# The compressed keys' chain ahead of the last quarter of the queries, and their rows loaded once

**Trace summary.** One profiled execution on the slowest core, in us unless ns is written; L12 is line 12 of the kernel. 1 busy time (PEld: TensorE's weight loads), 2 busy tenths in 40 slices (PEclk: granted clock), 3 DMA queues, 4 the chain that ended last, 5 costly groups with the idle time before them and its releaser, 6 DMA issues. The chain is left out here.

```text
span 796.3 us, 19463 instructions; the slowest of 8 cores (791.0 to 796.3 us)
## 1 busy us (share of the span) xinstructions
PE 648.3 (81%) x6434; PEld 354.4 (45%) x6452; DVE 468.3 (59%) x944; ACT 377.9 (47%) x718; POOL 153.8 (19%) x407
## 2 busy tenths in 40 slices
PE   2981769988899889999899998885573799998667
PEld 2430445544556445564444443442532355453246
DVE  3473776687776987759787760101453977772042
ACT  1232023633654557546467777763241056666611
POOL 1045012324343223322122222422000000000000
PEclk9885555766999999999899999998876699999969
DMA  7767529231323224203022000003602202000000
GB/s 176 141 143 133 84 54 241 46 62 31 65 32 59 48 35 64 36 1 49 2 36 37 2 2 3 2 2 69 129 11 85 69 2 67 27 2 1 1 0 27
DMA packets 43625, 41.36 MB, mean 52 GB/s; under 512 B 11378, under 2 KB 38780, under 8 KB 42890
## 3 DMA queue, kind: packets, MB, share of 16 engines
q1 hardware_dynamic: 43466, 40.09, 24.9%
q0 software_dynamic: 64, 0.04, 0.1%
HBM read 29.19 MB, written 5.77 MB: 44 GB/s over the span
## 5 line engine op out<-in xcount | busy, mean ns | idle before, releaser
L1225 ACT ACTIVATE A_probs<-A_psum 128x512 f32<-128x512 f32 x384 | 216.1, 598 | 141.8 <-PE A_psum L1009 138.1
L1313 DVE TENSOR_REDUCE A_max<-A_psum 128x1 f32<-128x768 f32 (+6 forms) x172 | 175.7, 1044 | 49.6 <-PE A_psum L1009 48.9
L1009 PE MATMUL A_psum<-A_Q,A_K 114*128 114x512 bf16 x288 | 102.3, 397 | 9.4 <-ACT A_probs L1225 5.8
L1009 PE MATMUL A_psum<-A_K,A_Q 112*128 112x512 bf16 (+8 forms) x384 | 98.9, 353 | 10.6 <-DVE A_max L1313 7.9
L2512 DVE TENSOR_REDUCE B_max<-B_psum 128x1 f32<-128x512 f32 x128 | 80.8, 685 | 22.6 <-PE B_psum L2360 19.0
L2494 ACT ACTIVATE B_probs<-B_psum 128x512 f32<-128x512 f32 x128 | 71.9, 596 | 43.7 <-PE B_psum L2360 43.1
L1009 PE MATMUL A_psum<-A_probs,Vf 128*32 128x256 f32 (+1 forms) x1280 | 83.2, 380 | 3.7 <-POOL A_probs L1471 1.6
L1471 POOL TENSOR_SCALAR_AFFINE_SELECT A_probs<-A_probs 128x256 f32<-128x256 f32 (+1 forms) x96 | 49.0, 514 | 168.7 <-ACT A_probs L1225 165.3
L1009 PEld LDWEIGHTS A_psum<-A_probs,Vf 128*32 128x32 f32 x1280 | 35.8, 113 | 42.4 <-issue 30.0
L2360 PE MATMUL B_psum<-B_Kb,B_Q 128*128 128x512 bf16 (+3 forms) x118 | 43.2, 366 | 12.2 <-PEq L2005 10.2
L1009 PEld LDWEIGHTS A_psum<-A_K,A_Q 96*128 96x128 bf16 (+3 forms) x384 | 31.2, 103 | 49.3 <-issue 37.6
(11 more groups left out here) (294 smaller groups left out, 1010.7 us busy)
## 6 DMA issues: line engine op xcount, KB each, us to landing
qd<-p_split SPq DMA_DIRECT2D x8, 384.0 KB, 7.9
A_Q<-qd SPq DMA_DIRECT2D x16, 192.0 KB
B_Dk<-in_b_dk SPq DMA_DIRECT2D x8, 384.0 KB
A_Q<-qd SPq DMA_DIRECT2D x16, 128.0 KB
A_Qc<-qd SPq DMA_DIRECT2D x8, 192.0 KB
A_KW<-A_K SPq DMA_DIRECT2D x12, 120.0 KB, 4.7
X<-in_x SPq DMA_DIRECT2D x4, 256.0 KB, 4.5
rope_q<-in_rope_q SPq DMA_DIRECT2D x1, 1024.0 KB, 14.3
```

The lines of the kernel that those rows point to most:

```text
L1009: return nc.tensor.matmul(out, stationary, moving, start=start, stop=True, skip_group_check=True)
L1225: nc.scalar.activation(probs[:, e % NP, :], src, ACT.Exp, scale=SCALE_A).then_inc(s_ar, 1)
L1313: op = nc.vector.reduce_max(dst, src, AX)
```

**Old kernel.**

| what | before |
| --- | --- |
| median time of 3 runs | 799.68 us |
| profiled execution, its own time | 797.79 us |
| its span, slowest core | 796.3 us |
| TensorE busy | 648.3 us (81%) |
| VectorE busy | 468.3 us (59%) |
| ScalarE busy | 377.9 us (47%) |
| GpSimd busy | 153.8 us (19%) |
| granted TensorE clock, 45 to 55, 65 to 75 and 150 to 170 us | 0.81, 0.50, 0.78 |

**Task.**

```python
qkv = x @ w_qkv
q = qkv[..., :di].reshape(b, n, KV_HEADS, G, DH).transpose(0, 2, 3, 1, 4)
...
kb = k[:, :, :nc * CBLK].reshape(b, KV_HEADS, nc, CBLK, DH) + k_pos[None, :, None]
vb = v[:, :, :nc * CBLK].reshape(b, KV_HEADS, nc, CBLK, DH) + v_pos[None, :, None]
ck = jax.nn.relu(kb.reshape(b, KV_HEADS, nc, CDIM) @ k_cw1 + k_cb1) @ k_cw2 + k_cb2
cv = jax.nn.relu(vb.reshape(b, KV_HEADS, nc, CDIM) @ v_cw1 + v_cb1) @ v_cw2 + v_cb2
ck = jnp.concatenate([jnp.broadcast_to(mem_ck[None], (b, KV_HEADS, 1, DH)), ck], axis=2)
...
csim = jnp.einsum('bhgnd,bhjd->bhgnj', q, ck) * SCALE
...
imp = jax.nn.softmax(imp, -1)[..., 1:]
sel_vals, sel_idx = jax.lax.top_k(imp, NSEL)
...
rq, rk = (_rope(q, pos), _rope(k, pos))
```

**Change tried.** On TensorE, the two second products of the compression stand ahead of the last quarter's projections. On ScalarE, the two relus stand ahead of the second quarter's rotated parts. On VectorE, the seven steps of the compressed keys and values stand ahead of the last quarter's steps. The six transfers write one query group (T = 0) only. After the exponential of the first round's importance, ScalarE copies the first group's rows to the three others, and TensorE's importance of a round waits for the copy of its group.

```diff
--- before.py
+++ after.py
@@ -286,15 +286,15 @@
         q_pe, q_act, q_dve, q_pool = per_q("QS"), per_q(("qh", "qm")), per_q("cesl"), per_q(("re", "rl"))
         pe = Steps(sems("p1_pe_steps"), ["T00", "T01", "T10", "T11", "TM00", "TM01", "TM10", "TM11",
                                          "K0", "KS0", "K1", "KS1", *q_pe[0], *q_pe[1], "ct0", "ct1", *q_pe[2],
-                                         "h0", "h1", *q_pe[3], "ck", "cv"])
+                                         "h0", "h1", "ck", "cv", *q_pe[3]])
         act = Steps(sems("p1_act_steps"), ["T00", "T01", "T10", "T11", "vk00", "vk01", "vk10", "vk11",
                                            "kh0", "kh1", *q_act[0], "km0", "km1", *q_act[1], "rh0", "rm0",
-                                           *q_act[2], "rh1", "rm1", "relu0", "relu1", *q_act[3], "rh2", "rm2",
+                                           *q_act[2], "relu0", "relu1", "rh1", "rm1", *q_act[3], "rh2", "rm2",
                                            "rh3", "rm3"])
         dve = Steps(sems("p1_dve_steps"), ["g00", "g01", "g10", "g11", "kc0", "ks0", "ka0", "kc1", "ks1", "ka1",
                                            "ke0", "ke1", "c0", "e0", "s0", "kl0", "kl1", "l0", "gk", "gv",
-                                           *q_dve[1], "xt0", "xt1", *q_dve[2], *q_dve[3],
-                                           "cka", "ckm", "ckh", "ckr", "ckmid", "cklo", "cva"])
+                                           *q_dve[1], "xt0", "xt1", *q_dve[2],
+                                           "cka", "ckm", "ckh", "ckr", "ckmid", "cklo", "cva", *q_dve[3]])
         pool = Steps(sems("p1_pool_steps"), ["vt0", "vt1", "rq0", "rq1", *q_pool[0], "rq2", *q_pool[1], "rq3",
                                              *q_pool[2], *q_pool[3]])
 
@@ -368,9 +368,8 @@
 
                 sp.wait_ge(dve.sem, dve.at(0, "cklo"))
                 for row, part in enumerate(K_PARTS):
-                    sp.dma_start(A["Kc"][DA * row:DA * row + DA].rearrange("r T u n -> r T (u n)"),
-                                 cks[:, part].rearrange("p h n -> p (h n)").unsqueeze(1)
-                                 .broadcast_to([DA, QT // 2, COLS])).then_inc(A["s_cmp"], 16)
+                    sp.dma_start(A["Kc"][DA * row:DA * row + DA, 0].rearrange("r u n -> r (u n)"),
+                                 cks[:, part].rearrange("p h n -> p (h n)")).then_inc(A["s_cmp"], 16)
                 sp.wait_ge(s_vs, 32)
 
             @block.tensor
@@ -430,8 +429,6 @@
                     nc.tensor.matmul(bank(H_BANK + kind), w1[:, kind, :], xT[:, kind].rearrange("p h r -> p (h r)"),
                                      start=True, stop=True).then_inc(pe.sem, 1)
 
-                te.wait_ge(dve.sem, dve.at(0, "s1"))
-                queries(3)
                 te.wait_ge(act.sem, act.at(0, "relu0"))
                 nc.tensor.matmul(bank(CT_BANK)[0:DA], w2[:, 0, :], h1[:, 0, :], start=True, stop=True).then_inc(pe.sem, 1)
                 te.wait_ge(act.sem, act.at(0, "relu1"))
@@ -439,6 +436,9 @@
                     last = nc.tensor.matmul(bank(CT_BANK + 1)[0:NBLK, DA * h:DA * h + DA],
                                             h1[:, 1, NBLK * h:NBLK * h + NBLK], w2[:, 1, :], start=True, stop=True)
                 last.then_inc(pe.sem, 1)
+
+                te.wait_ge(dve.sem, dve.at(0, "s1"))
+                queries(3)
 
             @block.scalar
             def _(sc):
@@ -479,11 +479,11 @@
                 plain(1)
                 roped(0)
                 plain(2)
-                roped(1)
                 for kind in range(2):
                     sc.wait_ge(pe.sem, pe.at(0, f"h{kind}"))
                     nc.scalar.activation(h1[:, kind, :], bank(H_BANK + kind), ACT.Relu,
                                          bias=b1[:, kind:kind + 1]).then_inc(act.sem, 1)
+                roped(1)
                 plain(3)
                 roped(2)
 
@@ -582,8 +582,6 @@
                                             ALU.add).then_inc(dve.sem, 1)
                 rope_products(2)
                 plain_low(2)
-                rope_products(3)
-                plain_low(3)
                 flat = "p h n -> p (h n)"
                 ve.wait_ge(pe.sem, pe.at(0, "ck"))
                 blocks = bank(CT_BANK)[0:DA].rearrange("p (h n) -> p h n", h=HA)[:, :, 0:NBLK - 1]
@@ -603,6 +601,8 @@
                 ve.wait_ge(pe.sem, pe.at(0, "cv"))
                 nc.vector.tensor_tensor(cv[:], bank(CT_BANK + 1)[0:NBLK - 1, 0:HA * DA].rearrange("p (h d) -> p h d", d=DA),
                                         b2v[0:NBLK - 1].unsqueeze(1).broadcast_to([NBLK - 1, HA, DA]), ALU.add).then_inc(dve.sem, 1)
+                rope_products(3)
+                plain_low(3)
 
             @block.gpsimd
             def _(po):
@@ -873,6 +873,7 @@
         s_m2 = sems("a_max_rows_loaded")
         s_rcp = sems("a_out_reciprocals")
         s_gate = sems("a_gates_ready")
+        s_kc = sems("a_compressed_keys_copied")
         sel = Steps(sems("a_selection_steps"), SEL_STEPS)
         fmax = Steps(sems("a_fine_max_steps"), ["hi", "lo"])
         outs = Steps(sems("a_output_steps"), OUT_POOL)
@@ -1027,6 +1028,7 @@
                         te.wait_ge(s_sr[r], 16)
                     out = into_dve(("imp", r, 0))
                     (T, u0), nb = round_of(r), blocks_of(r)
+                    wait(te, s_kc, T)
                     for u in range(SLOTS):
                         for t in range(2):
                             for g in range(GA):
@@ -1230,6 +1232,12 @@
                     part = imp[:, :, 0:blocks_of(r)]
                     nc.scalar.activation(part, part, ACT.Exp, scale=SCALE_A / GA).then_inc(s_e, 1)
 
+                def copy_compressed_keys():
+
+                    sc.wait_ge(A["s_cmp"], 16 * 6)
+                    for T in range(1, QT // 2):
+                        nc.scalar.copy(Kc[0:R_BLK, T], Kc[0:R_BLK, 0]).then_inc(s_kc, 1)
+
                 def take_cols(n):
 
                     sc.wait_ge(s_pv, STEP_AT[n + 1])
@@ -1249,6 +1257,8 @@
                         exp_bank(x, i)
                     elif tag == "imp exp":
                         block_exp(x)
+                        if x == 0:
+                            copy_compressed_keys()
                     elif tag == "cols":
                         take_cols(x)
                     elif tag == "out":
```

**Effect.** New time over old: 1.0032, so close to no change.

The kernel after took 801.24 us (median of 22 runs) against 798.93 us of the kernel before on the same chips; the ratio is 1.0032 with a 95% interval of 1.0020 to 1.0043. So it is slower by about 2.6 us (by the ratio), a third of a per cent, where 799.5 us, in effect no change, was forecast. Every ratio in this document leaves out the executions in which the cores of one die ran slower at a lower clock; the medians are over all. The profiled execution took 804.06 us, with a span of 802.5 us on core 3.

A forecast was written before the change was run, and what follows sets the result against it. The first block's end, set by GpSimd's values' transfer, was taken as the bound; 1.1 us late less 0.5 us given back made about +0.6 us. From 797.79 us profiled and 799.68 us median, it forecast 799.5 us, range 795.5 to 803.5.

The forecast's parts named there:

- the +0.6 us to which the steps were summed: First block's end: values' transfer 1.1 us late, less a guessed 0.5 us from smaller transfers; ScalarE's copies free.
- The rival that the prediction named for a slower result: First block's end moves 1.1 us or more, TensorE idles longer at half clock, attention slips: about 802 us; no chance given.
- What bounds the first block: End of first block, 74.67 us on GpSimd: GpSimd's end, behind the values' transfer, comes last, not SyncE's.
- SyncE was said to be done some 5 us earlier: First block: second product starts near 52 instead of 55.38, VectorE's key chain ends at 57.6, so SyncE finishes earlier.
- The last quarter 1.1 us late: First block, VectorE: last quarter's first step waits from 56.47 to about 57.6 us, delaying the values' transfer and block's end.
- Smaller key transfers give back 0.5 us: First block's end: smaller transfers leave the DMA engines freer for the values' transfer, a guessed gain of 0.5 us.
- ScalarE's three copies fall where it waits for selection, and cost nothing: ScalarE: the three added copies fall in its wait for selection, at no cost.
- later stages shift as a whole: Everything behind the first block: moves with the block's end, the sum staying about +0.6 us.

**Why the prediction was right or wrong.**

The main cause of the slowdown is the number of instructions that the change adds to ScalarE's stream, and not what they do. The kernel before, with a wait that is met already and three 48x1 copies added on ScalarE and nothing else changed, took 1.0029 times the time of the kernel before (1.0018 to 1.0040); the whole change took 1.0032 times (1.0020 to 1.0043). With the change's three copies made one instruction, so that two instructions are added and not four, the same data copied and the same waits kept, the ratio was 1.0007 (0.9989 to 1.0024).

- **The time.** 799.5 us was forecast in a range of 795.5 to 803.5, in effect no change. The median was 801.24 us, within the range, but the 2.6 us against the kernel before are clear of noise and four times the +0.6 us to which the steps were summed. The rival that the prediction named for a slower result, a start of the attention that slips, gave 802 us; that comes close to the time by luck, as the start slipped by 0.45 us only.
- **What bounds the first block: right.** The prediction took GpSimd's end, with the values' transfer behind the last quarter of the queries, for what the attention's start waits on, and not SyncE's key transfers. After the change SyncE waited 4.6 us for the block's end (core 3) where it had waited 2.9 (core 4), and the start did not come earlier with it. With the values' transfer issued ahead of GpSimd's last two steps, the attention started 1.8 us earlier than after the change. SyncE was said to be done some 5 us earlier; counted from VectorE's addition of the positions, a step ahead of everything that was changed, it was 2.0 us on the mean of the cores. Nothing in the sum hung on it.
- **The last quarter 1.1 us late: right on six of the eight cores.** Counted from that same addition, the quarter's first VectorE step is 1.1 to 1.2 us late there, as forecast. On the other two the last projections ran at half of TensorE's clock (5.72 us against 3.70 on cores 4 and 3), after TensorE had waited 2.40 us for the relus, and that step is 3.5 us late, which was not foreseen; on the mean of the cores the values' transfer is 1.7 us late.
- **Smaller key transfers give back 0.5 us: a guess with no row behind it, and the runs do not confirm one size.** GpSimd's closing drain, which ends when its transfer has landed, fell from 5.81 to 4.58 us. But with the new order alone and the large transfers kept it was 4.60 us as well, so the drain's 1.23 us cannot be put down to the transfers' size. In the old order the smaller transfers made it 5.35 us (with three copies) and 4.75 us (with one). The attention's block starts 0.45 us later counted from the addition of the positions, where the sum said +0.6: close, with 1.69 us in place of 1.1 and 1.23 us in place of 0.5, so the agreement is in part luck. The order alone gave a later start (74.57 us against 73.88) and a ratio of 1.0008; the smaller transfers with the copies alone gave an earlier one (73.12 us) and a ratio of 1.0016.
- **"ScalarE's three copies fall where it waits for selection, and cost nothing": this step failed,** and with it that later stages shift as a whole. The copies take 1.64 us (at 75.8 us on core 3), and ScalarE's next work comes 4.6 us behind them, so they cost nothing there. But with their wait they move every later instruction of ScalarE by four places. ScalarE pauses for 0.3 us at fixed places of its stream, a multiple of 128 instructions apart; moved by four places, exponential 362 of the 384 of the first attention comes to stand on one, with TensorE's scores already there, and the pause is no longer hidden: its step takes 1.42 us instead of 1.14 on every core of all five kernels with four instructions more, and 1.14 to 1.15 in the four kernels with two more or none. The Trainium skill, in "Runtime: NRT & Kernel Launch", section "Instruction fetch mechanics", says that an engine's instructions are fetched in blocks of 256 and that the cost of crossing one is "mostly hidden". The trace agrees that there are fixed places, but they are multiples of 128 apart (827, 1723 and 1851 with two more instructions, 955 with none) and some are in plain sight. No run here shows that the pauses are fetches.
- **How 0.3 us become more.** Behind the attention stands a feed-forward stage in which the granted clock dips to half speed, on most cores twice, on some once for longer. Call exponential 362 late where its step takes 1.42 us. In the 32 core profiles of the four kernels without the late exponential, the way from the last exponential of the first attention to the first of the second takes 97.5 to 99.2 us. In the 40 of the five kernels with it, 18 take 100.5 to 102.4 us. In 16 of these the second dip lasts 10.2 us instead of 3.4 (in the other two both dips are one of 20 us), and on the changed kernel's core 4 the 20 products that took 2.47 us take 4.26. The moment of the first dip tells the long stages from the others without an exception in the 72 profiles (the limit was read off afterwards): in the 18 it begins 4.76 to 4.93 us after the last exponential, in the other 22 with the late exponential at most 3.54 or at least 4.95 us, and in the 32 without it at most 3.81 or at least 5.19 us. So one and the same stream of instructions costs some 3 us more or less by where the clock's changes fall in it, and the limit between the two lies within 0.02 us (4.93 and 4.95). That the shift of 0.28 us brought the 18 to the wrong side of it is argued, not shown.
- **How the program loses what some cores lose.** The metric is the slowest of eight cores. In the timed runs of the kernel before with the four idle instructions, against the kernel before on the same chip, the mean span of the cores rose by 1.6 us (793.7 to 795.3) and the slowest core's by 2.5 us (796.6 to 799.1).

What stays open: whether the late exponential is the whole of it. The kernels with four more instructions have other pauses as well (at instructions 1211 and 1979), and no run moved one alone. In the profiles they are also slower ahead of the late exponential: from the first exponential to the 312th the mean of the cores is 372.2 to 373.6 us in the five, 371.4 to 372.3 us in the four, so 1.1 us there beside 1.3 us in the stage behind the attention (99.4 against 98.1 us). The count of instructions is shown as the cause by the timed runs; of its paths, the one through the late exponential is only the one that the traces show best. Nor is it shown what the new order costs by itself, as its interval (0.9995 to 1.0021) holds 1.

**What to carry to other kernels.**

When an edit adds instructions to an engine with a long unrolled stream, count them as a change of place for everything behind them. If a small loss appears far from the edit, put the same number of idle instructions into the old kernel before looking for the cause in the work. Here one copy with a broadcast in place of three took the loss away because of where it left the instructions behind it; another count can as well put a pause where it shows. Where the metric is the slowest of several cores, look at the stretches of all cores: a loss of 3 us on some of them is the loss of the program, and one core's trace may not show it (core 3, whose trace was the slowest here, took 98.9 us through that stage and core 4 took 101.0).

**What the runs showed of the hardware that was not expected.**

- ScalarE pauses for about 0.3 us at fixed places of its instruction stream, a multiple of 128 instructions apart (955, 1339 and 1595 in the kernel before; 1211, 1467 and 1979 with four more; 827, 1723 and 1851 with two more). A pause shows only where the engine would otherwise start at once, and the profile then puts it down to the engine that it had waited for (0.81 us idle "PE" against 0.53).
- The dip of TensorE's clock behind the attention lasts longer or shorter by when it begins: 18 of 72 core profiles took 100.5 to 102.4 us from the last exponential of the first attention to the first of the second (the others 97.1 to 99.2), exactly those in which the first dip began 4.76 to 4.93 us after the last exponential.
- With a wait and small products ahead of the last projections, these ran at half speed on 16 of the 40 cores profiled in that order (5.25 to 5.90 us), exactly those on which TensorE had waited 2.40 us; with waits of 0.98 to 1.48 us they took 3.70 to 4.49 us. In the old order no core of 32 took over 4.38 us.
- GpSimd's drain at the end of a block that issued a transfer late ended 0.14 us after the transfer had landed: 3.9 to 6.8 us in the kernels before and after (means 5.81 and 4.58). It was as short (4.60) with the large key transfers in the new order, so their size alone does not set it.
